# Turning queries and keys by transposing DMAs instead of on TensorE

**Profile.** One profiled execution on the slowest core, in us unless ns is written; L12 is line 12 of the kernel. 1 busy time (PEld: TensorE's weight loads), 2 busy tenths in 40 slices (PEclk: granted clock), 3 DMA queues, 4 the chain that ended last, 5 costly groups with the idle time before them and its releaser, 6 DMA issues. The chain is left out here.

```text
span 1139.3 us, 28005 instructions
## 1 busy us (share of the span) xinstructions
PE 1003.9 (88%) x10821; PEld 835.6 (73%) x10821; DVE 748.6 (66%) x1942; ACT 554.8 (49%) x899; POOL 432.1 (38%) x602
## 2 busy tenths in 40 slices
PE   2689999999999999999999863399999999999996
PEld 2477777777777777777777652388889888898986
DVE  8477877787777878787777642265554656655453
ACT  2355656666565656565666521334433443433342
POOL 4021222232334233432333247134554635554462
PEclk8799999999999999999999975599999999999999
DMA  9500000000101010010100004140523506052322
GB/s 326 219 11 7 20 12 20 12 30 21 39 21 39 21 34 26 21 37 18 36 16 31 20 27 147 42 130 5 145 38 110 136 12 148 6 142 59 90 33 24
DMA packets 48956, 66.32 MB, mean 58 GB/s; under 512 B 4466, under 2 KB 43703, under 8 KB 47696
## 3 DMA queue, kind: packets, MB, share of 16 engines
q1 hardware_dynamic: 36560, 50.13, 13.0%
q0 software_dynamic: 12288, 14.69, 7.5%
HBM read 37.41 MB, written 29.62 MB: 59 GB/s over the span
## 5 line engine op out<-in xcount | busy, mean ns | idle before, releaser
L1065 ACT ACTIVATE act_out<-h_bank,b_now 128x512 f32<-128x512 f32 x128 | 87.2, 689 | 151.8 <-PE h_bank L1020 139.8
L1037 PE MATMUL o_bank<-w_hi,g_hi 128*128 128x256 f32 x512 | 150.5, 294 | 11.3 <-DVE g_lo L1145 11.3
L1037 PE MATMUL o_bank<-w_hi,g_lo 128*128 128x256 f32 x512 | 146.3, 286 | 0.0
L1037 PE MATMUL o_bank<-w_lo,g_hi 128*128 128x256 f32 x512 | 146.3, 286 | 0.0
L1106 POOL TENSOR_TENSOR w_lo<-w_raw,w_hi 128x2048 fp32r<-128x2048 f32 x15 | 69.1, 4608 | 143.6 <-ACT w_hi L1078 79.5
L1143 DVE CAST g_hi<-act_out 128x512 fp32r<-128x512 f32 x128 | 86.9, 679 | 49.4 <-ACT act_out L1065 49.3
L1117 POOL DMA_INDIRECT out<-yw,token x64 | 104.5, 1633 | 16.3 <-issue 16.1
L1037 PEld LDWEIGHTS o_bank<-w_hi,g_hi 128*128 128x128 f32 x512 | 98.6, 193 | 16.4 <-DVE g_lo L1145 16.2
L1168 DVE TENSOR_TENSOR y<-o_bank,b_t 128x256 f32<-128x256 f32 x64 | 27.2, 425 | 118.1 <-PE o_bank L1037 117.9
L1020 PE MATMUL h_bank<-xT_hi,w_hi 128*128 128x512 f32 x256 | 101.7, 397 | 2.6 <-issue 2.6
L1020 PE MATMUL h_bank<-xT_lo,w_hi 128*128 128x512 f32 x256 | 101.7, 397 | 0.0
(11 more groups left out here) (224 smaller groups left out, 2621.4 us busy)
## 6 DMA issues: line engine op xcount, KB each, us to landing
w_raw<-in_L_ffn_W SPq DMA_DIRECT2D x16, 1024.0 KB, 6.5
expert_rows<-r_xn SPq DMA_DIRECT2D x8, 1040.0 KB, 17.4
rows<-expert_rows SPq DMA_DIRECT2D x16, 520.0 KB, 4.3
ctx_now<-in_ctx SPq DMA_DIRECT2D x32, 128.0 KB
out<-x_all SPq DMA_DIRECT2D x32, 128.0 KB
x_all<-in_x SPq DMA_DIRECT2D x1, 3968.0 KB, 15.9
expert_rows<-r_xn,r_sidx POOLq DMA_INDIRECT x64, 2.6
b_t<-in_L_ffn_b SPq DMA_DIRECT2D x1, 1024.0 KB, 9.7
```

Of the source, the lines that this page charges most:

```text
L1037: mm = pe.matmul(o_bank[r % 2][:, 0:DIM], l[:, m, r * P:(r + 1) * P], w[:, m, :], start=k == 0, stop=k == 3 * MT - 1)
L1065: a.activation(act_out[m % 2][:], h_bank[m % 4][:], ACT.Gelu, bias=b1_now[:, m:m + 1]).then_inc(gelu_s, 1)
```

**Old kernel.**

- time, median of 3 runs: 1139.41 us (1135.39 to 1145.79)
- profiled execution, its own time: 1141.09 us
- profiled execution, its span: 1139.3 us
- mean granted TensorE clock: 0.955
- TensorE busy: 1003.9 us, 88%
- VectorE busy: 748.6 us, 66%
- ScalarE busy: 554.8 us, 49%
- GpSimd busy: 432.1 us, 38%

**Computes.**

```python
x = x + self_attention(layernorm(x))             # 16 heads of 16, weights quantized, biases
x = x + cross_attention(layernorm(x), ctx)       # no biases; rope turns q and k
x = x + experts(layernorm(x))                    # top 2 of 8, at most 1024 rows each
# attention, per head: q, k, v of [128, 16]
attn = softmax(q @ k.T * scale)                  # [128, 128]
y = attn @ v
```

**Modification.** The queries and keys of a layer lie side by side in one tile `qk`, and their turned forms in `qkT`. A DMA issued by SyncE turns the queries once their low part is written (`q_lo`, a new semaphore), a second one the keys (`qk_lo`). The stages `turn_q`, `turn_k` of TensorE, `turned_q` of ScalarE and `turned_k` of VectorE are gone. SyncE gets a list of its own, with the context's loads and the residual's stores in it, and is no longer in a loop. In the cross layer VectorE splits the queries when their high part is there, without waiting for the keys' high part. The lists of all engines are new. Waits that kept PSUM banks safe are moved to the stages that now use them last.

```diff
+PE_ORDER   (whole)
+    a1.rows_a c4.columns_b c3.project_v a2.turn_back a1.turn_max_a c4.weigh a2.turn_o a1.columns_a
+    c4.turn_back a2.project_out c4.turn_o c3.rows_a a1.rows_b a0.turn_x r5.turn c4.project_out c3.turn_max_a
+    a0.project_qk c2.turn_x r5.logits r6.rank c3.columns_a a1.turn_max_b c2.project_qk a1.columns_b c3.rows_b
+    a0.project_v a1.weigh c3.turn_max_b
+DVE_ORDER  (whole)
+    r7.chosen c5.invert c5.normalize r7.total a0.norm_stats a3.residual c4.max_a a1.split_x c3.norm_stats
+    c3.norm_aggr c4.turned_max_a c5.residual r8.place c3.norm_apply a2.max_b r6.logits c3.split_x r6.top
+    r6.which r7.ranks a2.turned_max_b a1.split_qk a0.norm_aggr c3.rotate c4.max_b c4.turned_max_b c3.split_qk
+    a1.max_a a2.invert a2.normalize r5.norm_stats r5.norm_aggr a1.turned_max_a r7.rank_of r7.limit
+    r5.norm_apply r6.which_float r6.one_hot a0.norm_apply
+ACT_ORDER  (whole)
+    r8.gate c4.split_ctx c6.turned_o a2.split_x r7.turned c4.split_x a2.split_qk c5.exp_a a3.exp_b a2.split_v
+    c4.split_qk a3.take_o c5.exp_b c4.split_v c5.take_o a3.turned_o a2.exp_a
+POOL_ORDER (whole)
+    r5.norm a0.norm c2.norm c2.split_ctx r7.scatter r6.gates c2.rotate r5.gap
+SP_ORDER   (whole)
+    c5.turn_q c5.turn_k c3.load a2.turn_q c6.keep a2.turn_k
...
-                tq=sb(f"{s}_tq", [P, HEADS, PARTS, HDIM], F16), tk=sb(f"{s}_tk", [P, HEADS, PARTS, HDIM], F16),
-                qT=sb(f"{s}_qT", [P, 2, HALF, P], F16), kT=sb(f"{s}_kT", [P, 2, HALF, P], F16),
+                qk=sb(f"{s}_qk", [P, 2, HEADS, PARTS, HDIM], F16), qkT=sb(f"{s}_qkT", [P, 2, 2, HALF, P], F16),
...
+        def turned(eng, s, b):
+            if b >= 0:
+                eng.wait_ge(s_turned[s][b % 2], 32 * (b // 2 + 1))
...
             def rows(half):
                 if half == 0:
-                    after(e, v["qT"], b)
-                    after(e, v["kT"], b)
+                    turned(e, s, b)
...
             def split_qk():          # ScalarE
...
-                reuse(e, v["kT_ps"], b)
-                e.activation(t["tq"][:, :, 0:3:2, :], twice(q), ACT.Copy, scale=scale)
-                e.activation(t["tk"][:, :, 0:2, :], twice(k), ACT.Copy).then_inc(v["qk_hi"], 1)
+                turned(e, s, b - 1)
+                e.activation(t["qk"][:, 0, :, 0:3:2, :], twice(q), ACT.Copy, scale=scale).then_inc(v["q_hi"], 1)
+                e.activation(t["qk"][:, 1, :, 0:2, :], twice(k), ACT.Copy).then_inc(v["qk_hi"], 1)
...
             def split_qk():          # VectorE
-                after(e, v["qk_hi"], b)
+                after(e, v["qk_hi" if s == "a" else "q_hi"], b)
...
+                e.scalar_tensor_tensor(t["qk"][:, 0, :, 1, :], q, scale, t["qk"][:, 0, :, 0, :], ALU.mult, ALU.subtract).then_inc(v["q_lo"], 1)
+                after(e, v["qk_hi"], b)
+                e.tensor_tensor(t["qk"][:, 1, :, 2, :], k, t["qk"][:, 1, :, 0, :], ALU.subtract).then_inc(v["qk_lo"], 1)
...
+        def sp_layer(e, s, b):
...
+            def turn(which):
+                after(e, v["q_lo" if which == 0 else "qk_lo"], b)
+                reuse(e, v["st_b"], b - 1)
+                turned(e, s, b - 2)
+                e.dma_start_transpose(T[s]["qkT"][:, b % 2, which],
+                                      T[s]["qk"][:, which].rearrange("p h c d -> p (h c d)")).then_inc(s_turned[s][b % 2], 16)
```

More of the change, by code:

```diff
@@ L105 @@
+    c4.turn_back a2.project_out c4.turn_o c3.rows_a a1.rows_b a0.turn_x r5.turn c4.project_out c3.turn_max_a
+    a0.project_qk c2.turn_x r5.logits r6.rank c3.columns_a a1.turn_max_b c2.project_qk a1.columns_b c3.rows_b
+    a0.project_v a1.weigh c3.turn_max_b
 """)
 ACT_ORDER = order_of("""
-    c4.take_o a0.split_x c4.turned_o r5.turned a1.exp_a c2.split_x a0.split_qk c3.exp_a a0.split_v a0.turned_q
-    a1.exp_b c2.split_qk c2.split_v a1.take_o r5.gate c2.turned_q a1.turned_o c3.exp_b c1.split_ctx
+    r8.gate c4.split_ctx c6.turned_o a2.split_x r7.turned c4.split_x a2.split_qk c5.exp_a a3.exp_b a2.split_v
@@ L115 @@
-    c3.turned_max_a r5.top r5.which r6.ranks c2.split_x a1.max_b a0.split_qk
+    r7.chosen c5.invert c5.normalize r7.total a0.norm_stats a3.residual c4.max_a a1.split_x c3.norm_stats
+    c3.norm_aggr c4.turned_max_a c5.residual r8.place c3.norm_apply a2.max_b r6.logits c3.split_x r6.top
+    r6.which r7.ranks a2.turned_max_b a1.split_qk a0.norm_aggr c3.rotate c4.max_b c4.turned_max_b c3.split_qk
+    a1.max_a a2.invert a2.normalize r5.norm_stats r5.norm_aggr a1.turned_max_a r7.rank_of r7.limit
@@ L116 @@
+    r5.norm_apply r6.which_float r6.one_hot a0.norm_apply
 """)
 POOL_ORDER = order_of("""
-    c3.norm c3.split_ctx r8.scatter c3.rotate r7.gates r6.gap a0.norm r5.norm
+    r5.norm a0.norm c2.norm c2.split_ctx r7.scatter r6.gates c2.rotate r5.gap
 """)
-MAX_LAG = max(lag for order in (PE_ORDER, ACT_ORDER, DVE_ORDER, POOL_ORDER) for _, lag, _ in order)
+SP_ORDER = order_of("""
+    c5.turn_q c5.turn_k c3.load a2.turn_q c6.keep a2.turn_k
+""")
+MAX_LAG = max(lag for order in (PE_ORDER, ACT_ORDER, DVE_ORDER, POOL_ORDER, SP_ORDER) for _, lag, _ in order)
@@ L246, in attention @@
         s_kept = sem("residual_stored")
+        s_turned = {s: [sem(f"{s}_qk_turned{i}") for i in range(2)] for s in "ac"}
         s_consts = sem("constants_ready")
@@ L252, in attention @@
         dve_chain, pool_chain = sem("dve_chain"), sem("pool_chain")
-        EVENTS = ("ln_stats rstd xn xT_ps xT_hi xT_lo ctx_hi ctx_lo qk_ps v_ps qk_hi qk_lo v rope_read rot qT_ps kT_ps qT kT "
+        EVENTS = ("ln_stats rstd xn xT_ps xT_hi xT_lo ctx_hi ctx_lo qk_ps v_ps q_hi qk_hi q_lo qk_lo v rope_read rot "
                   "s_a s_b nm_a nm_b nmT_ps_a nmT_ps_b nmT_a nmT_b st_a st_b p_a p_b pv os rows_ps on oT_ps oT "
@@ L311, in turn_x @@
                 after(e, v["xn"], b)
+                reuse(e, v["v"], b)
                 reuse(e, v["x_out"], b - AHEAD + 1)
@@ L332, in project_qk @@
                 after(e, v["xT_lo"], b)
+                reuse(e, v["qk_lo"], b)
                 reuse(e, v["oT"], b - AHEAD + 1)
@@ L347, in project_v @@
                 linear(wk[0][:, DIM:2 * DIM], 0 if s == "a" else 1, 2, 1, s == "a").then_inc(v["v_ps"], 1)
[L349 to L365, removed]
             def scores(half, left, right, shifted):
@@ L371, in scores @@
                         g = half * (HALF // 2) + i
-                        m = e.matmul(score[s][odd][:, i * P:(i + 1) * P], t[left][64 * odd:64 * odd + 64, b % 2, g, :],
-                                     t[right][64 * odd:64 * odd + 64, b % 2, g, :], start=i == 0,
+                        m = e.matmul(score[s][odd][:, i * P:(i + 1) * P], t["qkT"][64 * odd:64 * odd + 64, b % 2, left, g, :],
+                                     t["qkT"][64 * odd:64 * odd + 64, b % 2, right, g, :], start=i == 0,
                                      stop=(not shifted and i == HALF // 2 - 1), skip_group_check=True)
@@ L389, in rows @@
                     after(e, v["p_a"], b)
-                scores(half, "qT", "kT", False).then_inc(v["s_a" if half == 0 else "s_b"], 1)
+                scores(half, 0, 1, False).then_inc(v["s_a" if half == 0 else "s_b"], 1)
             def turn_max(half):
@@ L399, in columns @@
                 after(e, v["nmT_a" if half == 0 else "nmT_b"], b)
-                scores(half, "kT", "qT", True).then_inc(v["st_a" if half == 0 else "st_b"], 1)
+                scores(half, 1, 0, True).then_inc(v["st_a" if half == 0 else "st_b"], 1)
             def weigh():
@@ L404, in weigh @@
                 after(e, v["p_b"], b)
-                after(e, v["qT"], min(b + AHEAD - 1, BATCH - 1))
+                after(e, v["qk_lo"], min(b + AHEAD - 1, BATCH - 1))
+                if s == "c":
+                    after(e, v["rope_read"], min(b + AHEAD - 1, BATCH - 1))
                 for g in range(4):
@@ L415, in turn_back @@
                 after(e, v["os"], b)
-                after(e, v["kT"], min(b + AHEAD - 1, BATCH - 1))
+                after(e, v["v"], min(b + AHEAD - 1, BATCH - 1))
                 for g in range(4):
@@ L435, in project_out @@
                 m.then_inc(v["y_ps"], 1)
-            return dict(turn_x=turn_x, project_qk=project_qk, project_v=project_v, turn_q=turn_q, turn_k=turn_k,
+            return dict(turn_x=turn_x, project_qk=project_qk, project_v=project_v,
                         rows_a=lambda: rows(0), rows_b=lambda: rows(1), turn_max_a=lambda: turn_max(0), turn_max_b=lambda: turn_max(1),
@@ L515, in split_v @@
                              ACT.Copy).then_inc(v["v"], 1)
[L517 to L521, removed]
             def exps(half):
@@ L538, in turned_o @@
                 e.activation(t["oT"][:].rearrange("p j q -> p (j q)"), wk[1][:, 0:DIM], ACT.Copy).then_inc(v["oT"], 1)
-            return dict(split_x=split_x, split_ctx=split_ctx, split_qk=split_qk, split_v=split_v, turned_q=turned_q, exp_a=lambda: exps(0),
+            return dict(split_x=split_x, split_ctx=split_ctx, split_qk=split_qk, split_v=split_v, exp_a=lambda: exps(0),
```

(18 more changed lines are left out.)

**Estimate beforehand.** TensorE was taken to bound the attention part: 1.8 us a turn saved less 0.4 us of new waiting is 1.4 us, times 32 turns 45 us, so 1139 - 45 = 1094, say 1095 us, range 1060 to 1210.

**After the run.** Change in run time: +1.7%.

The kernel after takes 1162.16 us, the median of 4 runs (1157.98 to 1163.78), against 1142.60 us for the kernel before in the same rounds: a ratio of 1.0174, 95% interval 1.0112 to 1.0236. The profiled execution took 1163.78 us, with a span of 1161.8 us.

The account below looks back on a forecast made before the run.

Parts of the forecast that it names:

- TensorE bounds the attention part: Attention part: TensorE busy 113.56 of 120 us, VectorE 94.61, ScalarE 74.14; TensorE stays the bound after the change.
- 1.8 us of its work a turn: TensorE, each turn: four groups of eight transposes removed, each holding it 0.46 us.
- A 256 KB transpose lands in about 3.1 us: New DMAs: latency from issue, on a straight line through plain ones of 520 and 1024 KB, 4.3 and 6.5 us.
- 3.3 us of latency hide: Self layer: VectorE work between split and first row maximum, 3.6 us, less about 0.3 for the scores, covers the DMA.
- 0.4 us of mean wait a turn: Each turn: new waiting because the fit is tight, taken off the 1.8 us saved, leaving 1.4 us.
- The way to the other side: Attention turns: transposes take 6.3 us or four queue; turn grows 4.2 us at worst, kernel about 1205; slower chance 0.38.
- The margin between 3.1 and 3.3 us: Self layer: estimated DMA latency of 3.1 us just fits within the 3.3 us that hide.
- The start was put at nothing: Start of the kernel: the forecast sum counts only 32 turns and has no term for the start.

**Why the prediction was wrong.**

The main cause, shown by experiment: the transposing DMA of the self layer's keys stands in SyncE's list behind the queries' transpose and the store of the residual, and SyncE issues one after the other. In an undisturbed turn it is issued 1.74 us after its data are ready, and TensorE idles for it in each of the 22 turns looked at, 1.3 to 1.5 us where undisturbed; from 80 to 700 us such waits add up to 54.5 us in 30 turns. With all transposes left out 31 turns took 546.4 us instead of 607.6, and the kernel 1091.4 us instead of 1162.2. With the store alone moved behind the keys' transpose it took 1129.4 us; with the self queries' transpose also left out, 1103.8. With the store left in its place but an eighth of its size it took 1163.0, so that the store costs through its place. For the queries' transpose it is open whether the keys wait for its issue (1.29 us) or for its transfer (about 1.4 us for the keys' in the row below); no run has one without the other. The start lost 15.1 us against the kernel before, 14.6 of them to the transposing DMAs.

The forecast was 1095 us and faster; 1162 us came out. Point by point:

- TensorE bounds the attention part, and 1.8 us of its work a turn goes away: right. With the transposing DMAs left out a turn took 17.63 us instead of 19.27, 1.64 less.
- A 256 KB transpose lands in about 3.1 us, estimated from plain loads of 520 and 1024 KB: right as a median, 3.1 and 3.2 us. By its rate it is slower than a plain DMA. The row at the end of this section shows about 210 GB/s while the keys' transpose runs. The Trainium skill ("DMA: Bandwidth & Descriptors", section "Latency and other measured facts") gives a DMA transpose 261 GB/s with a non-contiguous middle dimension and about 350 to 400 for the contiguous case; this trace shows less than either, and the measurement decides here.
- 3.3 us of latency hide behind other work after the keys' split, so 3.1 just fits: this is the step that failed. The 3.3 was close, as TensorE came to the scores 3.5 us after the split. But the 3.1 us were counted from the split to the landing, as if the DMA were issued at the split. The issue came 1.74 us later, behind 1.29 us for the queries' transpose and 0.57 for the store, so that 4.9 us had to hide and not 3.1. In place of the 0.4 us of mean wait a turn that was forecast, an undisturbed turn had 1.3 to 1.5, and the 30 turns from 80 to 700 us had 1.8 on average.
- The way to the other side that was named, four transposes queueing on the one issuing engine, has this queue in it, but with about 3 us of waiting in each layer and 1205 us. What happened is smaller and in one layer only; the cross layer's transposes were waited for not once from 300 to 500 us. That the measured 1162 us lies between 1095 and 1205 is luck: neither working gives it.
- The margin between 3.1 and 3.3 us left no room for late landings. In 13 of 22 turns looked at TensorE waited 1.76 to 2.86 us. In 4 of them the keys' transpose landed 4.5 to 4.6 us after its issue, and in 9 it was issued 0.4 to 1.1 us later still, since the issue ahead of it lasted longer. In all 13 a 16 KB packet of the instruction queue began within 4.0 us of the issue of the queries' transpose, and in none of the other 9; that it is the cause is not shown. Undisturbed turns take 18.7 us and gain on the 19.4 of before; the disturbed ones take it back, and the mean is 19.60.
- The granted clock, which fell to 0.94 to 0.99 of full in the stretches of 120 us from 80 to 680, follows the idle waits. With TensorE kept busy during them by matmuls whose result is not used it was 1.00 from 320 to 560, where it had been 0.97 and 0.94, and the kernel still took 1158.2 us.
- The start was put at nothing, without a reason. It lost 15.1 us up to the first self residual. From TensorE's first transposes of `x` to that residual it is 24.7 us in the kernel before, 39.9 in the kernel after and 25.2 with no transposing DMAs, so 14.6 us are the transposes'. The first pair was issued from 36.3 us on, over 8.59 us instead of 2.6, and held TensorE until 47.0, a wait of 10.83 us. With seven of eight stores of zeros moved out of the start 7.0 us came back.

The DMA share and rate in the kernel after from 409 to 412 us, 40 equal slices; the first block is the tail of the queries' transpose and the store, the block after the gap the keys' transpose:

```profile
DMA  9999999995100028999999999999999590000000
GB/s 195 242 160 243 308 352 341 382 328 164 28 0 0 0 51 167 198 229 218 208 225 201 236 181 222 195 232 205 184 195 205 96 267 0 0 0 0 0 0 0
```

**What to carry to other kernels.**

When an operation moves from a compute engine to a DMA, count its latency from the moment its data are ready, with the issue time of everything that stands before it in the issuing engine's list; here a store that nobody waited for, 0.57 us to issue, cost 30 to 33 us through its place. The Trainium skill ("DMA: Bandwidth & Descriptors", section "Rules for kernel authors") advises to issue a DMA early, compute, and wait for it late. The cross layer's transposes agree, with no wait from 300 to 500 us. The self layer's show what has to be added: what can be issued late goes last. Give a DMA on the path of every turn a margin for its slow landings, not its median. And look at what an experiment's own edit does before its first result is read: here the clearing of two blank tiles delayed the start by 7.8 us, which could be taken for a cost of the new lists.

**What the hardware showed.**

- In an undisturbed turn the issue of a 256 KB transpose occupied SyncE's queue for 1.24 to 1.30 us when another stood beside it, and that of a plain store 0.57 us whether it moved 128 or 16 KB. The issue is no fixed cost: in 9 of 22 turns the one or the other lasted up to 2.36 and 1.37 us, and the first two transposes, issued during the starting traffic, 8.59 us together.
- While a transpose moves its data all 16 DMA engines are busy, at about 210 GB/s, where the slices with the plain store ahead of it reached 382 in the same row.
- In 4 of 22 turns a landing took 4.5 to 4.6 us instead of 3.1, and one 16 KB packet of instructions fell into each, though by its share it takes only one engine for about 1 us. That it delays the landing is likely and not shown. Packets of this queue are in the kernel before, too, where no turn waits for a DMA; its turns from 108 to 634 us all take 19.4 to 19.8 us.
- While GpSimd cleared a tile of 128 x 4096 fp16 for 3.65 us, an operation of VectorE on 128 x 256 fp32 took 3.67 us, where its like took 0.35 later in the same run. That was seen once.
